# Two narrow feed-forward layers with tokens stationary and 64 channels moving

### What is the reference?

```python
x = x + attention(layernorm(x))      # 16 heads of 64, Fenwick mask: a token sees near tokens and powers of two back
x = x + ffn(layernorm(x))            # x: (16, 2048, 1024)

def ffn(x):                          # Win (1024, 64), W1, b1, W2 (64, 16), Wout (64, 1024)
    s = einsum('btd,dm->btm', x, Win) + bin_
    h = relu(s[..., None] * W1 + b1)            # 16 hidden values for each of 64 channels
    g = einsum('btmh,mh->btm', h, W2) + b2
    return einsum('btm,md->btd', g, Wout) + bout
```

### Which lines change?

In the chunks of the main loop the operands of the two layers change places. The tokens are the stationary side (128 at a time) and 64 channels move: 16 matmuls of 64 columns stand where 8 of 256 columns stood. The results have tokens in the partitions. ScalarE copies them to SBUF (for the first layer each channel twice), TensorE turns them with two transposes into another part of the same PSUM bank, and ScalarE copies them out again with the bias. The input layer moves from step 12 to step 11, its transposes stand in step 12, three hidden passes move to step 12 and one is left in step 14. The second layer moves ahead of the weighted values of step 15, and its transposes stand behind the V job. The last chunks keep the old form.

```diff
@@ pool_jobs
-                 ("V", a, 0), ("V", a, 1), ("V", a, 2), ("WI", b, 0), ("PJ", n, 0),
+                 ("V", a, 0), ("WI", b, 0), ("V", a, 1), ("V", a, 2), ("PJ", n, 0),
@@ ScalarE
+            def s_tokens(c):
+                act.wait_ge(m_wi, c + 1)
+                if c:
+                    act.wait_ge(m_gtr, c)
+                act.activation(view(sdup, 0, (128, TPC), (64, 2), (1, 64)),
+                               view(bank_of("WI", c, 0), 0, (64, TPC), (0, 2), (1, 64)), AF.Copy).then_inc(m_st)
+            def s_channels(c):
+                act.wait_ge(m_str, c + 1)
+                act.activation(sdup[:, :], bank_of("WI", c, 0)[:, :].bitcast(BF16)[:, 512:512 + CH], AF.Identity,
+                               bias=col[:, BIN:BIN + 1], scale=1.0).then_inc(m_wie)
+            def g_tokens(c):
+                act.wait_ge(m_w2, c + 1)
+                act.activation(sdup[:, 0:128], bank_of("W2", c, 0)[:, 0:128], AF.Copy).then_inc(m_gt)
+            def g_channels(c):
+                act.wait_ge(m_gtr, c + 1)
+                if c:
+                    act.wait_ge(m_wo, 4 * c)
+                act.activation(gaug[0:64, :], bank_of("W2", c, 0)[0:64, :].bitcast(BF16)[:, 512:512 + CH],
+                               AF.Identity, bias=col[0:64, B2:B2 + 1], scale=1.0).then_inc(m_w2e)
...
                         far_exp(TPC * (n + 1))
                         if ahead and n:
                             ln1_rstd(n + 2)
+                        if prev:
+                            s_tokens(n - 1)
                         if n:
                             v_copy(n + 1, 1)
                     if s == 12:
+                        if prev:
+                            s_channels(n - 1)
+                            for ic in range(3):
+                                hidden(n - 1, ic)
                         if nxt and n:
                             v_copy(n + 1, 2)
-                        if prev:
-                            s_copy(n - 1)
...
                     if s in (13, 14) and prev:
-                        for ic in range(4 * s - 52, 4 * s - 48):
+                        for ic in (range(3, 7) if s == 13 else (7,)):
                             hidden(n - 1, ic)
                     if s == 15:
+                        if prev:
+                            g_tokens(n - 1)
                         ln2_rstd(TPC * n)
-                        if prev:
-                            g_copy(n - 1)
                         if nxt:
                             v_copy(n + 1, 3)
+                        if prev:
+                            g_channels(n - 1)
@@ TensorE
+            def w_in_tokens(c):
+                b = take("WI", c, 0)
+                for i in range(TPC):
+                    pe.wait_ge(m_x2t[i], 16 * (c + 1))
+                    for d in range(NDC):
+                        x0 = d * CH + i * 128
+                        m = pe.matmul(b[:, i * 64:i * 64 + 64], xT2[:, x0:x0 + 128], win[:, d * 128:d * 128 + 64],
+                                      start=(i == 0 and d == 0), stop=(i == TPC - 1 and d == NDC - 1))
+                m.then_inc(m_wi)
+            def s_transposes(c):
+                pe.wait_ge(m_st, c + 1)
+                b = bank_of("WI", c, 0)[:, :].bitcast(BF16)
+                for i in range(TPC):
+                    m = pe.transpose(b[:, 512 + i * 128:640 + i * 128], sdup[:, i * 128:(i + 1) * 128], ident[:, :])
+                m.then_inc(m_str)
+            def w_2_tokens(c):
+                b = take("W2", c, 0)
+                for ic in range(8):
+                    pe.wait_ge(m_h, 8 * c + ic + 1)
+                    for i in range(TPC):
+                        h0 = ic * CH + i * 128
+                        m = pe.matmul(b[:, i * 64:i * 64 + 64], hid[:, h0:h0 + 128],
+                                      w2exp[:, ic * 128:ic * 128 + 64], start=(ic == 0 and i == 0),
+                                      stop=(ic == 7 and i == TPC - 1))
+                m.then_inc(m_w2)
+            def g_transposes(c):
+                pe.wait_ge(m_gt, c + 1)
+                b = bank_of("W2", c, 0)[:, :].bitcast(BF16)
+                for i in range(TPC):
+                    m = pe.transpose(b[0:64, 512 + i * 128:640 + i * 128], sdup[:, i * 64:(i + 1) * 64], ident[:, :])
+                m.then_inc(m_gtr)
...
                     scores(S)
+                    if s == 15 and prev:
+                        w_2_tokens(n - 1)
                     if s not in (2, 10) and S >= 2:
                         pv(S - 2)
...
                     if s == 11:
+                        if prev:
+                            w_in_tokens(n - 1)
                         if nxt:
                             far_scores(TPC * (n + 1))
                             if n:
                                 v(n + 1, 1)
                     if s == 12:
+                        if prev:
+                            s_transposes(n - 1)
                         if nxt and n:
                             v(n + 1, 2)
-                        if prev:
-                            w_in(n - 1)
...
                     if s == 15:
-                        if prev:
-                            w_2(n - 1)
                         if nxt:
                             v(n + 1, 3)
+                        if prev:
+                            g_transposes(n - 1)
```

More of the change, by code:

```diff
@@ L185, in build_program @@
         m_exp, m_fx = sem("exp"), sem("far_exp")
+        m_st, m_str = sem("s_tokens_copied"), sem("s_transposed")
+        m_gt, m_gtr = sem("g_tokens_copied"), sem("g_transposed")
         m_wie, m_h, m_w2e = sem("s_copied"), sem("hidden"), sem("g_copied")
@@ L1027, in _ @@
                     scores(S)
+                    if s == 15 and prev:
+                        if n == 1:
+                            pe.wait_ge(m_w2x, 1)
+                            pe.wait_ge(m_wu, 16)
+                        w_2_tokens(n - 1)
                     if s not in (2, 10) and S >= 2:
@@ L1076, in _ @@
                     if s == 11:
+                        if prev:
+                            if n == 1:
+                                pe.wait_ge(m_wf, 16)
+                            w_in_tokens(n - 1)
                         if nxt:
@@ L1081, in _ @@
                     if s == 12:
+                        if prev:
+                            s_transposes(n - 1)
                         if nxt and n:
                             v(n + 1, 2)
-                        if prev:
-                            if n == 1:
-                                pe.wait_ge(m_wf, 16)
-                            w_in(n - 1)
                     if s == 14 and nxt:
@@ L1092, in _ @@
                     if s == 15:
-                        if prev:
-                            if n == 1:
-                                pe.wait_ge(m_w2x, 1)
-                                pe.wait_ge(m_wu, 16)
-                            w_2(n - 1)
                         if nxt:
                             v(n + 1, 3)
+                        if prev:
+                            g_transposes(n - 1)
             def last_transposes(k, src, o):
```

### What did one profiled run look like?

One profiled execution on the slowest core, in us unless ns is written; L12 is line 12 of the kernel. 1 busy time (PEld: TensorE's weight loads), 2 busy tenths in 40 slices (PEclk: granted clock), 3 DMA queues, 4 the chain that ended last, 5 costly groups with the idle time before them and its releaser, 6 DMA issues.

```text
span 684.4 us, 17804 instructions; the slowest of 8 cores (680.7 to 684.4 us)
## 1 busy us (share of the span) xinstructions
PE 642.6 (94%) x5692; PEld 449.3 (66%) x5692; DVE 525.2 (77%) x868; ACT 376.1 (55%) x873; POOL 347.4 (51%) x477
## 2 busy tenths in 40 slices
PE   1999799999999999999999999999999999999784
PEld 1685376767767677776757676776766676675342
DVE  4314778787788989989786878777787989978875
ACT  2345256657474655656574755656574655646444
POOL 4000635546246986858591322525256785898600
PEclk9999999999999999999999999999999999999795
DMA  8999711424525243442546343432437143221313
GB/s 185 170 164 202 132 32 39 135 77 80 123 49 153 57 132 63 94 116 40 155 64 155 61 127 64 108 109 58 137 55 155 33 116 103 48 78 33 93 35 135
DMA packets 110504, 67.82 MB, mean 99 GB/s; under 512 B 97679, under 2 KB 97807, under 8 KB 110416
## 3 DMA queue, kind: packets, MB, share of 16 engines
q1 hardware_dynamic: 104688, 57.71, 35.0%
q0 software_dynamic: 5728, 8.98, 8.7%
HBM read 35.29 MB, written 16.78 MB: 76 GB/s over the span
## 4 chain that ended last, share of the span: by engine, by line
PE 73%; DVE 9%; DMA 6%; issue 5%; ACT 4%; POOL 3%; DVEq 0%; ACTq 0%; SPq 0%; POOLq 0%
PE p_job L875 28%; PE p_job L965 14%; PE p_job L891 13%; PE p_sc L906 6%; PE p_o L926 4%; DMA s_wqkv<-wqkv 3%; PE p_o L956 3%; DMA s_oT<-s_obuf 2%; POOL s_tmp L379 2%; PE p_job L1000 2%; DVE s_pm L453 2%; DVE s_obuf L463 2%; PE p_job L983 2%; ACT s_hid L714 1%; PE p_job L991 1%
## 5 line engine op out<-in xcount | busy, mean ns | idle before, releaser
L379 POOL TENSOR_TENSOR s_tmp<-s_vaug,s_sct 128x264 bf16<-128x264 bf16 x248 | 164.9, 698 | 175.1 <-PE p_o L956 173.2
L875 PE MATMUL p_job<-s_xT,s_wqkv 128*128 128x256 bf16 x2048 | 242.6, 272 | 2.2 <-DMA s_wqkv<-wqkv 1.0
L453 DVE TENSOR_TENSOR s_pm<-s_pm,s_mask 128x512 bf16<-128x512 bf16 (+1 forms) x256 | 150.5, 591 | 89.5 <-ACT s_pm L691 86.9
L875 PEld LDWEIGHTS p_job<-s_xT,s_wqkv 128*128 128x128 bf16 x2048 | 194.5, 98 | 27.4 <-issue 3.7
L691 ACT ACTIVATE s_pm<-p_sc 128x512 bf16<-128x512 f32 (+1 forms) x256 | 147.9, 581 | 62.8 <-PE p_o L926 48.3
L359 POOL TENSOR_TENSOR s_x<-s_x,s_bpb 128x256 f32<-128x256 f32 x128 | 103.1, 839 | 120.1 <-DVE s_bpb L558 66.7
L965 PE MATMUL p_job<-s_wproj,s_oT 128*128 128x512 bf16 x496 | 119.5, 385 | 3.4 <-DMA s_oT<-s_obuf 3.4
L891 PE MATMUL p_job<-s_wqkv,s_xT 128*128 128x512 bf16 x512 | 120.7, 379 | 0.0
L906 PE MATMUL p_sc<-s_qZ,s_kT 128*128 128x256 bf16 x496 | 97.1, 276 | 0.2 <-ACT s_pm L691 0.2
L664 ACT ACTIVATE s_qT<-p_job,s_col 128x256 bf16<-128x256 f32 x128 | 53.7, 470 | 68.6 <-PE p_job L875 66.6
L926 PE MATMUL p_o<-s_vaug,s_pm 128*128 128x66 bf16 x992 | 71.9, 194 | 9.2 <-DVE s_obuf L463 4.7
(11 more groups left out here) (90 smaller groups left out, 541.4 us busy)
## 6 DMA issues: line engine op xcount, KB each, us to landing
s_x<-x SPq DMA_DIRECT2D x32, 512.0 KB, 4.3
y<-s_x SPq DMA_DIRECT2D x31, 512.0 KB, 3.5
s_wqkv<-wqkv POOLq DMA_DIRECT2D x3, 2048.0 KB, 34.5
s_wproj<-wproj POOLq DMA_DIRECT2D x1, 2048.0 KB, 64.1
s_xT<-s_xn SPq DMA_TRANSPOSE x59, 3.1
s_bpb<-bproj SPq DMA_DIRECT2D x1, 512.0 KB, 15.2
y<-s_x SPq DMA_DIRECT2D x2, 256.0 KB, 2.1
s_oT<-s_obuf SPq DMA_TRANSPOSE x31, 3.1
```

The source lines that it names most:

```text
L379: pool.tensor_mul(far_set(t, j, w0, 4 * SLOT), vaug[:, v0 + w0:v0 + w0 + 4 * SLOT], view(sct, (t % TPC) * 48 + j * 16 + 4 * g, (1, 4), (0, ...
L453: dve.tensor_tensor(pm[:, p0:p0 + w], pm[:, p0:p0 + w], mask[:, 0:w], OP.min).then_inc(m_mask)
L875: t = pe.matmul(b[:, k * CH:(k + 1) * CH], wqkv[:, w:w + 128], xT[:, x0:x0 + CH], start=(k == 0 and d == 0), stop=(k == 1 and d == NDC - 1))
```

### What were the times without the change?

| | |
|---|---|
| time, median of 3 runs (range) | 685.96 us (685.9 to 686.98) |
| the profiled execution | 686.28 us |
| its span on the slowest core | 684.4 us |
| TensorE matmul busy | 642.6 us, 94% |
| VectorE busy | 525.2 us, 77% |
| ScalarE busy | 376.1 us, 55% |
| GpSimd busy | 347.4 us, 51% |

### Faster or slower?

About level: a run takes 0.21% less time than it did.

The changed kernel takes 685.17 us in the median against 686.57 us for the kernel before, timed in turn on the same chip. The ratio is 0.9979 with a 95% interval of 0.997 to 0.9987: 1.4 us faster, where 8.4 us were forecast, and outside the forecast range of 673 to 682 us.

A forecast was written before the change was run, and what follows sets the result against it. The prediction took TensorE to bound the kernel: 0.28 + 0.82 = 1.10 us saved a chunk, less 0.5 us for waits, net 0.6 us times 14, is 8.4 us. It forecast 677.6 us, range 673 to 682.

The forecast's parts named there:

- The side: Whole kernel: the change makes it faster, chance 0.89; within 0.2% 0.06, slower 0.05.
- 0.5 us of waits for ScalarE: Both layers: charge per chunk for TensorE reaching the first transposes early and the second layer needing the eighth hidden pass.
- 0.82 us a chunk: Second layer: saving from 1.42 us to 0.60 us, the latter 16 narrow matmuls at 0.48 us plus two transposes.
- The 1.42 us charged for the old form: Second layer before the change: time read from the rows, with a short wait for the last hidden pass.
- The second round trip hides behind the V matmuls: Second layer's copy out, transposes and copy back: no cost charged, as V matmuls cover them.
- 0.06 us each: Two 128-column transposes after each layer: estimated as half of a 256-column matmul of 0.11 us.
- The first layer's sum: Input layer: 0.88 us falls to 0.60 us, transposes included, saving 0.28 us a chunk.
- the prediction's own reading, 356.4 us: Hidden passes: ScalarE stays full until about 356.4 us, so the second layer, able to start at 356.0, ends near 356.6.
- The reading that TensorE bounds the kernel: Where the change acts: TensorE, busy 94% of the span, sets the time unless another engine makes it wait.

### Why was the prediction wrong?

The side was right and the size was not: 8.4 us forecast, 1.4 us measured (ratio 0.9979, interval 0.997 to 0.9987). The forecast held that TensorE sets the pace, so that 1.10 us less of its work in each of 14 chunks (0.28 us from the first layer, 0.82 us from the second) comes through, less 0.5 us of waits for ScalarE.

- **Main cause: the second layer was credited with 0.82 us a chunk, and its new form, as built, has almost nothing to save.** The 1.42 us charged for the old form were read from one chunk and held waiting. The mean over the chunks was 1.15 us, and with ScalarE's passes halved, so that nothing waited, the eight wide matmuls took 0.88 us. The narrow ones took 0.47 us then, and the two transposes cost 0.32 us. What TensorE could save was 0.88 - 0.47 - 0.32 = 0.09 us, not 0.82 us. Put in alone, in its new place ahead of the weighted values, the layer made the kernel slower: 690.5 us, ratio 1.0068 (1.0054 to 1.0082).
- **Even that does not reach the end, since the layer ends when ScalarE does.** Before and after the change, and with the hidden passes in their old order (four in step 13, four in step 14), its last matmul started 0.14 to 0.18 us after the last hidden pass ended. With both layers narrow and the passes in their old order, TensorE waited pair by pair, the layer took 1.51 us on average, and the kernel 689.85 us (ratio 1.0059). The prediction saw this wait, but set the sum up as a full saving less a charge of 0.5 us for both layers.
- **"The second round trip hides behind the V matmuls" was false.** The second copy of the result stood, in ScalarE's order, behind the layer-norm step that waits for VectorE (2.41 us idle in one chunk) and the V copy. It ended 0.82 us later than before, though the layer's matmuls ended 0.73 us earlier, and the output layer waited for it: 2.9 us in all between 100 and 590 us, where TensorE had waited 0.5 us before. With the layer-norm step put behind the copies, these waits were gone and the kernel took 682.9 us, ratio 0.9948 (0.9934 to 0.9961). The Trainium skill, "PSUM — Partial Sum Buffer", section "Engine vs sequencer instructions", says that ScalarE's queue is strictly first in, first out; this run agrees.
- **The transposes: 0.06 us each was right for the first layer (0.112 us the pair) and far too little for the second.** There the pair took 0.232 us, and TensorE lost another 0.09 us ahead of it. With 128 instead of 64 stationary columns, the same pair took 0.112 us, and nothing was lost ahead of it.
- **The first layer's sum was right, and on its own worth nothing.** It fell from 0.873 to 0.500 + 0.112 = 0.61 us a chunk, 0.26 us against 0.28 forecast. Put in alone with the passes in their old order, the kernel took 686.53 us, ratio 1.001, because the second layer's wait for ScalarE grew by 0.22 us (1.152 to 1.370 us).
- **What made the change faster at all was a part that the prediction did not price by itself: three hidden passes moved into step 12.** They fill time in which ScalarE stood idle (0.94 us in one chunk) and end the last pass 0.76 us earlier; the prediction's own reading, 356.4 us where the rows before had 357.2 us, was right about that. With the first layer alone this order turned the ratio from 1.001 into 0.9961; with both layers, from 1.0059 into 0.9979. The price is that the exponential of step 13 starts 0.8 us later and VectorE's aggregate ends 0.3 us later.
- **The reading that TensorE bounds the kernel was too simple.** Summed over 13 chunks of the traces, the two layers took 5.6 us less of TensorE's time (2.03 to 1.60 us a chunk, waits in them included), but its other groups took 3.7 us more: the two waits that grew (for the second copy, and the one told below) and the loss ahead of the narrow transposes, less some waits of before that are gone. The 13 chunks became 1.85 us shorter, about what was measured. The busy share stayed at 94%. The Trainium skill, "Perfetto Trace Analysis", section "Identifying the Most-Contended Engine", says that matmul busy share does not measure well how close TensorE is to its roofline; here it stayed the same while TensorE's waits grew.

One of these waits is that of a V job for VectorE's residual add, which frees its PSUM bank (2.35 us between 100 and 590 us, under 0.15 us before). Nearly all of it falls in five of the 14 chunks. In four of these the add ends within 0.02 us of where it ended before, and 0.18 us later in the fifth, while TensorE comes to the V job 0.5 to 0.9 us earlier. So TensorE's earlier arrival brings this wait, not VectorE's delay.

What stays open: what the second layer's form is worth once its copy is not late. With the layer norm behind the copies the kernel had 0.9948, with the first layer alone and the same order of the passes 0.9961, and the intervals overlap. No run has the narrow second layer in its old place, or the new order of the passes with the first layer in its old form. Halving the hidden passes brought the changed kernel only to 683.21 us: ScalarE's load alone is not what holds the rest.

### What carries over to other kernels?

Before crediting a cheaper job, split its measured time into work and waiting, over all its repetitions: a group of matmuls fed piece by piece by another engine ends when the feeder ends, whatever the matmuls cost. When a result takes an extra trip through an engine that works in order, look at what stands ahead of the trip's last step in that engine's program, and at what that waits for; here moving one such wait behind the copies took off another 0.3%, where the whole change had taken off 0.2%. Where engines are this close to each other, a gain on one shows only after the order of work on the others has been fitted to it.

### What was not expected of the hardware?

- A transpose with 64 stationary columns is dearer than one with 128: 0.232 against 0.112 us the pair, with the same 128 columns moving, and another 0.09 us of TensorE's time ahead of the pair. The Trainium skill, "TensorE: Matmul & The Clock Gate", section "Weight-path perf modes — Fast Weight Load (FWL) and DoubleRow", says that the fast weight load is on when the number of weights is 128 and the type is not FP32. The two forms, both bf16, fit that; no run here shows the load's own speed.
- A halved hidden pass (128 of 256 columns) brought the kernel before only 0.27%, although the second layer's wait (3.3 us between 100 and 590 us) nearly went.
